# Attention weights split inside the expert loop of a mixture-of-experts and attention kernel

### Which function is being tuned?

```python
x = x + _L0_conv_ref(_gn(x), gate_w, w1, w2, w3)   # mixture of 8 experts, top 2
x = x + _L1_conv_ref(_gn(x), w_qkv, w_proj, b_proj)  # channel attention, top 9
...
# first layer, x: 512 tokens x 256 channels
for e in range(E):
    h = jax.nn.gelu(x @ w1[e].T, approximate=False) * (x @ w3[e].T)
    out = out + combine[:, e:e + 1] * (h @ w2[e].T)
...
# second layer
qkv = xt @ w_qkv.T
scores = jnp.einsum('bdn,ben->bde', q, k) * SCALE
...
out = out @ w_proj.T + b_proj
```

### Which lines change?

- `PIECE` goes from 512 to 256 columns, so `wl` has eight pieces. Its load is issued right after the second expert's weights, and the loop's eight units each split one piece: ScalarE's copy between `ab_hi` and `h_high`, GpSimd's subtraction between `ab_lo` and `y_lo`. GpSimd's loop runs over experts 3 to 6 instead of 2 to 5.
- VectorE's `h_low` of a unit is issued one unit later, between the next unit's `multiply` and `apply_gate`.
- The last expert's raw weights are loaded before expert 5's. ScalarE issues gelu of expert 6 before the last expert's weight copy, and both gelus of the last expert's first image before its h copies. `add_acc` moves behind the first image's gating.

```diff
-PIECE = 512
+PIECE = 256
...
             sp.dma_start(w_raw[:, 1, :], w_moe[P:2 * P, :]).then_inc(w_in[1], 16)
+            sp.dma_start(wl_raw[:], w_attn).then_inc(wl_in, 16)
...
             load(4, 0)
+            sp.dma_start(w_raw[:, 2, :], w_moe[LAST * P:E * P, :]).then_inc(w_in[2], 16)
             load(5, 1)
             load(6, 0)
-
-            sp.dma_start(w_raw[:, 2, :], w_moe[LAST * P:E * P, :]).then_inc(w_in[2], 16)
-            sp.dma_start(wl_raw[:], w_attn).then_inc(wl_in, 16)
...
+            def wl_low(k):
+                pool.wait_ge(wl_hi_ready, k + 1)
+                piece = bass.ds(k * PIECE, PIECE)
+                low(wl_lo[:, piece], wl_raw[:, piece], wl_hi[:, piece], wl_lo_ready)
+
+            expert_lo(2, 0)
+            pool.wait_ge(wl_in, 16)
             with pool.Fori(1, E // 2 - 1) as i:
-                for s in range(2):
-                    expert_lo(2 * i + s, s)
-            expert_lo(LAST - 1, 0)
+                for j in range(2):
+                    e, s = 2 * i + 1 + j, 1 - j
+                    pool.wait_ge(w_in[s], loads_of(e, s))
+                    for f in range(FT):
+                        ab_lo(e, s, f)
+                        wl_low(FT * (e - 3) + f)
+                        y_lo(e, s, f)
...
-            pool.wait_ge(wl_in, 16)
-            for f in range(FT):
-
-                for k in (2 * f, 2 * f + 1):
-                    pool.wait_ge(wl_hi_ready, k + 1)
-                    piece = slice(k * PIECE, (k + 1) * PIECE)
-                    low(wl_lo[:, piece], wl_raw[:, piece], wl_hi[:, piece], wl_lo_ready)
                 y_lo(LAST, 1, f, raw=2)
...
+            act.wait_ge(wl_in, 16)
             with act.Fori(1, E // 2 - 1) as i:
...
                         ab_hi(e + 1, 1 - s, f)
+                        wl_high(FT * (e - 2) + f)
                         h_high(e, s, f)
                         y_hi(e + 1, 1 - s, f)
             act.wait_ge(w_in[2], 16)
             for f in range(FT):
+                gelu_a(LAST - 1, f)
                 ab_hi(LAST, 1, f, raw=2)
-            act.wait_ge(wl_in, 16)
-            for f in range(FT):
-                wl_high(2 * f)
-                wl_high(2 * f + 1)
-                gelu_a(LAST - 1, f)
                 h_high(LAST - 1, 0, f)
                 y_hi(LAST, 1, f, raw=2)
-            for b in range(B):
-                for f in range(FT):
-                    gelu_a(LAST, f, image(b), FT * b)
-                    h_high(LAST, 1, f, image(b), FT * b)
+            for f in range(FT):
+                gelu_a(LAST, f, image(0))
+            for f in range(FT):
+                h_high(LAST, 1, f, image(0))
+            gelu_a(LAST, 0, image(1), FT)
+            h_high(LAST, 1, 0, image(1), FT)
+            gelu_a(LAST, 1, image(1), FT)
+            h_high(LAST, 1, 1, image(1), FT)
...
-            def unit(e, s, f):
-                multiply(e, s, f)
-                apply_gate(e, s, f)
-                h_low(e, s, f)
-
             for e in range(2, LAST):
                 if e % 2 == 0:
                     dve.wait_ge(gates_in[e // 2], 16)
                 for f in range(FT):
-                    unit(e, e % 2, f)
+                    multiply(e, e % 2, f)
+                    if f:
+                        h_low(e, e % 2, 0)
+                    elif e > 2:
+                        h_low(e - 1, 1 - e % 2, 1)
+                    apply_gate(e, e % 2, f)
...
             for f in range(FT):
                 multiply(LAST, 1, f, image(0))
+                if f == 0:
+                    h_low(LAST - 1, 0, 1)
                 apply_gate(LAST, 1, f, image(0))
-                add_acc(f)
+            add_acc(0)
             h_low(LAST, 1, 1, image(0), ready=last_lo_ready[1])
             multiply(LAST, 1, 0, image(1), FT)
             apply_gate(LAST, 1, 0, image(1), FT)
+            add_acc(1)
             block_sum(0)
```

### What does the profiler show before the change?

How to read it: one execution, slowest core, us unless ns; L and a number is a source line. 1 busy time by engine, 2 the same in 40 slices (tenths; PEclk the granted TensorE clock), 3 DMA queues, 4 the chain that set the end, 5 groups by cost and what they waited for, 6 DMA issues and landing times.

```text
span 108.1 us, 1697 instructions
## 1 busy us (share of the span) xinstructions
PE 100.1 (93%) x518; PEld 79.8 (74%) x518; DVE 78.7 (73%) x184; ACT 53.6 (50%) x115; POOL 55.6 (51%) x65
## 2 busy tenths in 40 slices
PE   5975999988999999999999999999899999999990
PEld 2324687755888888888888878899699788797780
DVE  1767567469778669679679671658998859999961
ACT  4037522248425724733742757633523667896520
POOL 2047975600847348448537549999522023459410
PEclk9999999999999999999999999999999999999998
DMA  2985043082950602601992000000000000000022
GB/s 77 259 291 210 0 130 161 0 289 87 305 208 23 268 0 32 262 0 43 396 428 103 0 0 0 0 0 6 3 0 0 0 6 3 0 0 0 0 97 97
DMA packets 3479, 10.23 MB, mean 95 GB/s; under 512 B 648, under 2 KB 1800, under 8 KB 3344
## 3 DMA queue, kind: packets, MB, share of 16 engines
q1 hardware_dynamic: 3184, 9.88, 26.1%
q10 hardware_dynamic: 288, 0.26, 0.7%
HBM read 9.60 MB, written 0.54 MB: 94 GB/s over the span
## 4 chain that ended last, share of the span: by engine, by line
DVE 33%; PE 28%; ACT 16%; issue 10%; POOL 3%; DMA 3%; SPq 2%; ACTq 1%; DVEq 1%; POOLq 0%
DVE h L959 19%; DVE ungated L950 8%; PE bank L623 6%; PE bank L783 5%; ACT gelu L430 5%; ACT w_hi L399 5%; PE bank L696 4%; DMA w_raw<-w_moe 3%; ACT h_hi L399 3%; PE bank L801 2%; ACT wl_hi L399 2%; DVE xn_lo L918 2%; PE bank L824 2%; PE bank L672 2%; SPq L243 2%
## 5 line engine op out<-in xcount | busy, mean ns | idle before, releaser
L287 POOL TENSOR_TENSOR w_lo<-w_raw,w_hi 128x256 fp32r<-128x256 f32 (+1 forms) x33 | 35.3, 1080 | 29.6 <-ACT w_hi L399 27.8
L399 ACT ACTIVATE h_hi<-h 128x512 fp32r<-128x512 f32 (+1 forms) x18 | 10.5, 585 | 29.2 <-DVE h L959 29.2
L959 DVE TENSOR_TENSOR h<-ungated,gates 128x512 f32<-128x512 f32 (+1 forms) x18 | 22.1, 1230 | 0.4
L623 PE MATMUL bank<-xn_hi,w_hi 128*128 128x512 f32 (+1 forms) x68 | 19.9, 374 | 0.1
L623 PE MATMUL bank<-xn_lo,w_hi 128*128 128x512 f32 (+1 forms) x68 | 19.6, 370 | 0.0
L623 PE MATMUL bank<-xn_hi,w_lo 128*128 128x512 f32 (+1 forms) x68 | 19.5, 368 | 0.0
L882 DVE TENSOR_TENSOR h_lo<-h,h_hi 128x512 fp32r<-128x512 f32 (+1 forms) x16 | 11.1, 698 | 8.8 <-ACT h_hi L399 8.7
L399 ACT ACTIVATE w_hi<-w_raw 128x512 fp32r<-128x512 f32 (+1 forms) x32 | 15.8, 512 | 0.9 <-DMA w_raw<-w_moe 0.7
L950 DVE TENSOR_TENSOR ungated<-gelu,bank 128x512 f32<-128x512 f32 (+1 forms) x18 | 11.3, 626 | 5.4 <-ACT gelu L430 4.7
L623 PEld LDWEIGHTS bank<-xn_hi,w_hi 128*128 128x128 f32 x68 | 12.1, 188 | 2.8 <-issue 0.6
L623 PEld LDWEIGHTS bank<-xn_hi,w_lo 128*128 128x128 f32 x68 | 12.2, 188 | 2.4
(11 more groups left out here) (130 smaller groups left out, 143.7 us busy)
## 6 DMA issues: line engine op xcount, KB each, us to landing
w_raw<-w_moe SPq DMA_DIRECT2D x7, 768.0 KB, 4.4
gates<-gate_rows SPq DMA_DIRECT2D x3, 512.0 KB, 4.9
wl_raw<-w_attn SPq DMA_DIRECT2D x1, 1024.0 KB, 8.0
x_sb<-x SPq DMA_DIRECT2D x4, 128.0 KB, 2.1
w_raw<-w_moe SPq DMA_DIRECT2D x1, 512.0 KB, 5.3
w_raw<-w_moe SPq DMA_DIRECT2D x1, 256.0 KB, 3.0
out<-expo SPq DMA_DIRECT2D x2, 128.0 KB, 1.7
out<-expo ACTq DMA_DIRECT2D x2, 128.0 KB, 1.7
```

The source lines that it names most:

```text
L287: nc.gpsimd.tensor_tensor(out_, whole, hi.bitcast(F32), ALU.subtract).then_inc(s, 1)
L399: copy = lambda out_, in_, **k: nc.scalar.activation(out_, in_, ACT.Copy, **k)
L623: last = mm(ps[:, cols], w, xx, start=(k == 0 and t == 0), stop=(k == 2 and t == CT - 1))
L959: tt_op(h[:, f, cols], ungated[:, s, f, cols], gates[:, bass.ds(e * T + cols.start, cols.stop - cols.start)], ALU.mult).then_inc(h_ready, 1)
```

### How fast was the old version?

| what | value |
|---|---|
| median time of 3 runs | 110.33 us (110.1 to 111.28) |
| time of the profiled execution | 109.84 us |
| its span | 108.1 us |
| PE (matmul) busy | 100.1 us, 93% of the span |
| DVE (VectorE) busy | 78.7 us, 73% |
| POOL (GpSimd) busy | 55.6 us, 51% |
| ACT (ScalarE) busy | 53.6 us, 50% |
| granted TensorE clock, mean | 0.997 of full speed |
| POOL `wl_lo<-wl_raw,wl_hi`, 4 pieces | 6.9 us, 1746 ns each |

### What was expected?

TensorE set the loop's pace at 4.19 us per unit, the ScalarE-VectorE ring at 3.92 was expected to overtake it. Sum: 110.3 + 2.2 lost - 1.0 given back, about 111.6 us, range 109.0 to 114.8.

### What happened to the run time?

The edit cost 7.1% of the run time.

The change made the kernel slower: 118.41 us median of 10 executions (117.27 to 119.12), against 110.23 us for the kernel before on the same chip (109.72 to 111.75). The ratio is 1.0709, 95% interval 1.0657 to 1.0761.

A forecast was written before the change was run, and what follows sets the result against it.

The forecast's parts named there:

- The direction and the mechanism: Expert loop: the low half enters the ScalarE-VectorE ring and GpSimd gets a third subtraction per unit; slower at chance 0.50.
- The growth of the ring: Expert loop: ring grows 0.6 to 0.9 us to 4.5 to 4.8, 0.3 to 0.6 over TensorE; 2.5 to 4.9 over eight units.
- the row of 1.02 us: Profile row of the kernel before: a VectorE low half beside GpSimd took 1.02 us, used to price the moved one.
- The new piece: Expert loop: GpSimd's added 256-column subtraction per unit, expected to take about 0.86 us.
- the row of 3.46 us for two pieces: Profile row of the kernel before; half of 3.46/2 gave about 0.86 us for a 256-column GpSimd piece.
- The gating was to gain: Expert loop: VectorE's gating, 1.63 us beside GpSimd's subtractions, moves behind them and might shrink by what the low half adds.
- The lead: Expert loop: h is ready before TensorE reads it; about 2 us hides part of the loss, leaving some 1.7 us.
- what is carried into the last expert: From loop end into the last expert: the loss was rounded up for carried delay, from some 1.7 to 2.2 us.
- What is given back: End of the loop: 6.9 us of GpSimd work and four ScalarE copies leave, shortening TensorE's waits by some 1 us.
- this load lies off the path: The earlier load was claimed to lie off the path; no term for it in the sum.
- The case for the other side: Expert loop: gating shrinks as much as the low half adds, ring stays below 4.19 us, end waits go: 109.2 us; faster 0.28.

### Why was the prediction wrong?

The main cause: VectorE's low half of h stands between product and gating, on the ring of ScalarE and VectorE (gelu, product, gating, ScalarE's copy of h, next gelu), and there waits for a GpSimd subtraction to end. It took 1.79 us there instead of 0.69, and the ring went from 3.92 to 5.02 us a unit, past TensorE's 4.19. With that one move undone and all else of the change kept, the kernel took 109.46 us, 0.9866 of the kernel before; with the low half still as late but behind the gating it took 110.23 us, ratio 0.9968. With the move made alone it took 117.78 us, ratio 1.0634, but with the loss in another place: the ring was 4.50 us, so about half of the growth in the loop needs the third GpSimd subtraction as well, and most of the loss arose behind the loop, where gating and low half met GpSimd's split of `wl` and TensorE waited 2.80 us at one place.

**The direction and the mechanism.** Slower was forecast as the likeliest case, at one chance in two, from the low half entering the ring beside GpSimd. That is what the runs showed. The time forecast, 111.6 us (its terms add up to 111.5), and the range, up to 114.8, were far too low against 118.41.

**The growth of the ring (failed: size).** Forecast were 0.6 to 0.9 us, a ring of 4.5 to 4.8 us, 0.3 to 0.6 us over TensorE's unit; measured were 1.1 us and 5.02, 0.83 us over it. Over eight units that is 6.6 us and not the 2.5 to 4.9 of the forecast. The low half was priced from one row beside GpSimd, 1.02 us, as if the two engines shared something in part. They take turns: in the kernel after, the low half (start 47.90) ended 0.54 us after the subtraction that had begun just before it, and with that subtraction cut from 1.29 to 0.74 us the low half fell to 1.19 us, again ending 0.54 us after it. If the row of 1.02 us also ended 0.54 us behind its GpSimd operation, it met only the last 0.5 us of that one (an estimate from that distance). The new piece, priced at 0.86 us, took 1.18 in the loop and would have taken 0.74 alone: the row of 3.46 us for two pieces held waits. The sign of turns was already in the kernel before: the gating, from 49.86 to 51.49, ended 0.54 us after GpSimd's pair at 50.95. The Trainium skill states this as a rule, in "SBUF — State Buffer", section "Who interferes with whom": a VectorE operation with two SBUF inputs contends with a GpSimd operation that reads SBUF, the pair of ports is an exclusive lock, and the loser is blocked. This case's traces agree, with the 0.54 us in three kernels; they also agree that an operation with one PSUM input stays out of it, the product at 0.69 us beside GpSimd.

**The gating was to gain (partly).** It falls behind GpSimd's long subtraction now, and shrank from 1.63 to 1.22 us. It did not fall to the 0.68 us that it took with the low half moved alone, because the new `wl` piece starts ahead of it: the extra split per unit costs 0.54 us in this order, and nothing in the order of before.

**The lead (right), and what is carried into the last expert (failed: size).** The forecast let 2 us of TensorE's lead hide a part of the loss. From a gating to the y products that read its h, the kernel after had 5.22 us at the loop's first unit (33.95 to 39.17) and 3.49 at its last (69.89 to 73.38): 1.7 us were used up. So at the last y products in the loop TensorE was 4.67 us behind the kernel before (73.38 against 68.71). For the delay carried into the last expert the sum had 0.5 us. Measured were 2.40: from there to the last expert's first y products TensorE took 6.94 us (to 80.32) where it had taken 4.54 (to 73.25), because this stretch waits for the late ring. A lead hides lateness only if something later on makes it up.

**What is given back (right).** Forecast was 1 us from taking the `wl` split out of the end of the loop. From the last expert's first y products to its last TensorE took 9.39 us and before 9.46, although a new wait of 0.84 us for a low half lies in it, so about 0.9 us came back; that wait ate it. The steps add up: 4.67 and 2.40 less 0.07 is 7.0 us, as between the two profiled executions. Without the low half's move the same change gained 1.3% on the kernel before. That kernel has the earlier load too, so that this load lies off the path was right.

**The case for the other side (fell).** It asked the gating to shrink by as much as the low half adds. From the product's start to the gating's the ring went from 0.72 to 2.33 us (47.29 to 49.62), 1.61 more; from the gating's start to the copy of h it went from 1.74 to 1.25 (49.62 to 50.87), only 0.49 less.

### What carries over to other kernels?

Before an operation is moved on an engine, find the ring that it enters: product, gating, copy of h and next gelu waited for one another, and 0.7 us of slack work that had filled VectorE's wait for the copy became 1.8 us in the ring. Where VectorE and GpSimd take turns as here, price a VectorE operation with both inputs in SBUF by the end of the GpSimd operation that it meets, plus the 0.54 us that followed it here, not by a row that met only a part of one. And where a late chain feeds the stage behind the loop, ask what takes the lead of the next engine back: here 2.4 us were lost behind the loop on top of the 4.7 in it. With the low half behind the gating the kernel took 110.23 us, ahead of it 118.41.

### What did the runs show of the hardware?

The collision works both ways: a GpSimd subtraction of 256 columns took 0.74 us alone, and 1.18 to 1.20 us when it began about 0.6 us before VectorE's operation ended, in every kernel that split `wl` in the loop. Both lengths are counted as busy time, so a busier engine here did no more work.

The granted clock fell to half early in some executions. With the low half put back behind the gating of its own unit, the view by stretches (stretch: length, then busy us and count of PE, PEld, DVE, ACT, POOL, then granted clock, DMA share, GB/s) has:

```profile
8.00:10.00 2.00, 0.71 (x4) 0.54 (x4) 1.42 (x5) 1.08 (x3) 2.00 (x4) 1.00 0.90 339
...
12.00:14.00 2.00, 2.00 (x6) 1.60 (x5) 0.20 (x1) 0.47 (x1) 2.00 (x3) 0.50 0.25 95
```

The clock lies at 1.2 GHz (0.50) from 12 to 14 us and back near 2.4 GHz afterwards (0.95 from 14 to 16 us); ahead of the fall TensorE was busy 0.71 of 2 us. In the profile of the kernel before the same stretch has 0.75 of 2 us and the clock stays at 1.00; with the low half late but behind the gating it has 0.38, and the clock falls later, to 0.50 from 16 to 18 us. So what decides it is left open.
